# A two-layer attention block with routed experts: a hand-set order of steps, maxima turned by transposes, spreads by shuffles

## The edit

The list of steps becomes a table of 58 rows: 20 steps are cut into finer ones, and each has a place in the order for every image and, where it opens PSUM banks, their numbers. The maxima are written into rows of 32 and turned by two transposes of the matrix engine. In layer 0 ScalarE copies them out and four 32-row matmuls with ones subtract them; in layer 1 VectorE subtracts them from the queries, and the value matmul's padded columns are ones, so that it yields the sums as well, which a VectorE shuffle spreads. The gate's weights are turned in a wider layout and spread by VectorE shuffles; the expert sums get four banks in place of two. TensorE gets 15, 8 and 8 matmuls of zeros in the prologue.

```diff
-STEPS = (("center", 0, 0), ("scale", 0, 1), ("newton", 0, 4), ("project", 0, 6), ("maxima", 0, 9),
...
-SKEW = 10
+PLAN = (
+    ("square", 0, (0, 1, 3, 13), ()),
+    ("var", 0, (2, 4, 7, 20), ((0,), (1,), (2,), (5,))),
...
+    ("scores", 0, (25, 40, 50, 53), ((0, 6), (6, 2), (4, 2), (6, 0))),
+    ("max0", 0, (32, 44, 52, 57), ()),
+    ("max1", 0, (34, 45, 54, 61), ()),
+    ("turn", 0, (38, 56, 60, 66), ((4,), (5,), (5,), (0,))),
+    ("shift", 0, (41, 59, 64, 72), ()),
+    ("again", 0, (43, 63, 70, 81), ((4, 0), (6, 2), (6, 4), (4, 6))),
...
+    ("resid", 1, (185, 187, 202, 207), ()),
+    ("center", 2, (188, 191, 206, 211), ((2,), (1,), (3,), (6,))),
...
+    ("gate", 2, (218, 222, 230, 234), ((7,), (2,), (7,), (2,))),
+    ("logits", 2, (221, 231, 233, 235), ()),
+)
...
-        take(("y", e), 4 + e % 2)
-        take(("w", e), 6 + e % 2)
+        take(("y", 0, e), 4 + e % 4)
...
-                            nc.gpsimd.tensor_scalar(diag[:, b, h, q, :], ident[:, :], mx[:, b, h, q:q + 1], -1.0,
-                                                    ALU.mult, ALU.mult).then_inc(S["diag", l], 1)
...
+            def shift(l, b):
+                key = ("turn", l, b)
+                if l == 0:
+                    filled(act, key)
+                    nc.scalar.activation(mrow[:, b, :], ps(key, 0, T), ACT.Copy, scale=-1.0).then_inc(free(key), 1)
...
+            def shift(l, b):
+                key = ("turn", l, b)
+                if l:
                     filled(dve, key)
...
+                    nc.vector.tensor_tensor(Q2[:, b, :], Q[:, b, 0:T], ps(key, 0, T), ALU.subtract).then_inc(free(key), 1)
+
+            def sums(l, b):
+                key = ("pv", l, b)
+                if l:
+                    filled(dve, key)
+                    nc.vector.stream_shuffle(den[:, b, :], ps(key, 0, T), [D1] * 32).then_inc(spread1, 1)
...
+            def spread(e):
+                nc.vector.stream_shuffle(wc[:, e % 2, :], wT[:, :], [e] * 32).then_inc(shuffled, 1)
...
+            def idle(key, times, lo=0):
+
+                for _ in range(times):
+                    mm(ps(key, lo), still[:, 0:P], still[:, lo:512], start=True, stop=True)
+
+            pe.wait_ge(still_set, 1)
+            idle(("prep_g", 0), 15)
...
+                    if b == 0:
+                        idle(key, 8, T)
...
+                        idle(q, 8)
...
+            def turn(l, b):
...
+                for q in range(KT):
+                    i = nc.tensor.transpose(ps(key, P * q, P * q + P), mx[l][:, b, q, :, :].rearrange("p h c -> p (h c)"), ident[:, :])
+                i.then_inc(full(key), 1)
+
+            def again(l, b):
...
+                if l == 0:
+                    for h in range(H):
+                        mm(bank_of("t", l, b, h)(0, 512).rearrange("p (t q) -> p t q", t=KT), onesr[rows(h), :],
+                           twice(mrow[rows(h), b, :]), start=True, stop=True, skip_group_check=True)
...
-            def spread(e):
...
-                mm(ps(key), w, wT[:, 0, :], start=True, stop=False)
-                mm(ps(key), w, wT[:, 1, :], start=False, stop=True).then_inc(full(key), 1)
```

More of the change, by code:

```diff
@@ L15 @@
 MASKED = -1e30
-STEPS = (("center", 0, 0), ("scale", 0, 1), ("newton", 0, 4), ("project", 0, 6), ("maxima", 0, 9),
[L20 to L23, removed]
-SKEW = 10
-def schedule(images):
-    order = sorted((at + SKEW * b, b, i) for i, (_, _, at) in enumerate(STEPS) for b in range(images))
-    return [(STEPS[i][0], STEPS[i][1], b) for _, b, i in order]
+PLAN = (
+    ("square", 0, (0, 1, 3, 13), ()),
+    ("var", 0, (2, 4, 7, 20), ((0,), (1,), (2,), (5,))),
+    ("ln", 0, (5, 8, 17, 26), ()),
+    ("r", 0, (6, 11, 19, 28), ()),
+    ("r2", 0, (10, 15, 24, 30), ()),
+    ("xr", 0, (9, 14, 23, 31), ()),
+    ("xn", 0, (12, 18, 27, 39), ()),
+    ("project", 0, (16, 29, 35, 46), ((3, 4), (4, 3), (2, 0), (6, 7))),
+    ("q", 0, (21, 33, 37, 48), ()),
+    ("k", 0, (22, 36, 42, 49), ()),
+    ("scores", 0, (25, 40, 50, 53), ((0, 6), (6, 2), (4, 2), (6, 0))),
[4 more added lines that the diff above has]
+    ("again", 0, (43, 63, 70, 81), ((4, 0), (6, 2), (6, 4), (4, 6))),
+    ("exp0", 0, (47, 67, 74, 88), ()),
+    ("exp1", 0, (51, 69, 78, 92), ()),
+    ("den", 0, (55, 75, 85, 98), ((4,), (3,), (0,), (6,))),
+    ("num", 0, (58, 77, 91, 106), ()),
+    ("inv", 0, (62, 80, 95, 111), ()),
+    ("weigh", 0, (65, 83, 100, 115), ()),
+    ("out", 0, (68, 89, 104, 118), ((1,), (1,), (7,), (1,))),
+    ("resid", 0, (71, 93, 107, 122), ()),
+    ("center", 1, (73, 96, 110, 124), ((2,), (1,), (0,), (4,))),
+    ("square", 1, (76, 99, 114, 127), ()),
+    ("var", 1, (79, 102, 116, 130), ()),
+    ("ln", 1, (82, 103, 119, 133), ()),
+    ("r", 1, (84, 105, 121, 135), ()),
+    ("r2", 1, (86, 108, 128, 137), ()),
+    ("xr", 1, (87, 109, 123, 138), ()),
+    ("xn", 1, (90, 112, 132, 139), ()),
+    ("project", 1, (94, 120, 140, 143), ((4, 5), (6, 7), (1, 0), (5, 4))),
+    ("q", 1, (101, 125, 142, 145), ()),
+    ("k", 1, (97, 129, 144, 148), ()),
+    ("scores", 1, (113, 134, 147, 157), ((4, 2), (6, 2), (6, 0), (2, 0))),
+    ("max0", 1, (117, 141, 150, 160), ()),
+    ("max1", 1, (126, 146, 151, 161), ()),
+    ("turn", 1, (131, 152, 155, 164), ((1,), (6,), (7,), (3,))),
+    ("shift", 1, (136, 154, 158, 168), ()),
+    ("again", 1, (149, 159, 167, 174), ((2, 4), (6, 4), (6, 0), (4, 6))),
+    ("exp0", 1, (153, 163, 172, 179), ()),
+    ("exp1", 1, (156, 165, 173, 181), ()),
+    ("num", 1, (162, 170, 180, 184), ((2,), (3,), (0,), (3,))),
+    ("den", 1, (166, 175, 183, 189), ()),
+    ("inv", 1, (169, 176, 186, 193), ()),
+    ("weigh", 1, (171, 178, 190, 197), ()),
+    ("out", 1, (177, 182, 195, 203), ((2,), (1,), (6,), (0,))),
+    ("resid", 1, (185, 187, 202, 207), ()),
+    ("center", 2, (188, 191, 206, 211), ((2,), (1,), (3,), (6,))),
+    ("square", 2, (192, 196, 210, 215), ()),
+    ("var", 2, (194, 199, 214, 219), ()),
+    ("ln", 2, (198, 201, 216, 225), ()),
+    ("r", 2, (200, 205, 220, 227), ()),
+    ("r2", 2, (208, 213, 223, 228), ()),
+    ("xr", 2, (204, 209, 224, 229), ()),
+    ("xn", 2, (212, 217, 226, 232), ()),
+    ("gate", 2, (218, 222, 230, 234), ((7,), (2,), (7,), (2,))),
+    ("logits", 2, (221, 231, 233, 235), ()),
+)
@@ L48, in hybrid_block @@
     L1 = T + P
-    ORDER = schedule(B)
-    SPREAD_AT = [max(e + 3, FT * e) for e in range(E)]
+    ROW = (0, D1)
+    ORDER = [(step, l, b, banks[b] if banks else ()) for _, step, l, b, banks in
+             sorted((place[b], step, l, b, banks) for step, l, place, banks in PLAN for b in range(B))]
     seat, nth, follows = {}, {}, {}
@@ L64, in take @@
             holder[i] = key
[L66 to L79, removed]
-        elif step == "project":
[L81 to L92, removed]
+    take(("prep_g", 0), 0)
+    take(("prep_t", 0), 2, 2)
+    for step, l, b, banks in ORDER:
+        if step in ("center", "var") and banks:
+            take(("norm", l, b), banks[0])
+        elif step == "project":
+            take(("yq", l, b), banks[0])
+            take(("yk", l, b), banks[1])
+        elif step in ("scores", "again"):
+            for p in range(2):
+                take(("s" if step == "scores" else "t", l, b, p), banks[p], 2)
+        elif step == "turn":
+            take(("turn", l, b), banks[0])
+        elif step in ("den", "num") and banks:
+            take(("pv", l, b), banks[0])
+        elif step == "out":
+            take(("o", l, b), banks[0])
         elif step == "gate":
-            place(("logits", l, b), i, i)
-        if (step, l, b) == ("values", 1, 0):
-            place(("shift",), i, ORDER.index(("residual", 1, 0)))
+            take(("logits", l, b), banks[0])
     for k in range(NK):
-        take(("h", k), 2 * (k % 2), 2)
-    take(("gate_t",), 7)
+        take(("h", 0, k), 2 * (k % 2), 2)
+    take(("gate_t", 0), 7)
     for e in range(E):
-        take(("y", e), 4 + e % 2)
-        take(("w", e), 6 + e % 2)
+        take(("y", 0, e), 4 + e % 4)
     with ExitStack() as ctx:
@@ L146, in hybrid_block @@
         Q = sb("q", [P, B, L1])
+        Q2 = sb("q2", [P, B, T])
         K = sb("k", [P, B, L1])
         V1 = sb("v1", [P, B, KT, H, 32])
-        mx = sb("mx", [P, B, H, KT])
-        diag = sb("diag", [P, B, H, KT, P], F32R)
+        mx = [sb(f"mx{l}", [P, B, KT, H, 32]) for l in range(2)]
+        mrow = sb("mrow", [P, B, T], F32R)
         pr = sb("pr", [P, B, H, KT * T])
+        den = sb("den", [P, B, T])
         rden = sb("rden", [P, B, T])
@@ L208, in hybrid_block @@
         stored = sem("stored")
+        zeroed = sem("zeroed")
         consts = sem("consts")
+        padded = sem("padded")
+        still_set = sem("still_set")
         cst = sem("cst")
         stats = sem("stats")
+        link = sem("group_chain")
         gact = sem("gact")
         prep_v = sem("prep_v")
-        prep_g = sem("prep_g")
         prep_a = sem("prep_a")
+        wqk_set = sem("wqk_set")
+        vbias = sem("vbias")
```

(238 more changed lines are left out.)

263 lines of the change are left out of this document (94 added, 169 removed).

## The program it belongs to

```python
x = x + L0(group_norm(x))      # channel RMS norm, 4 heads of 32, softmax over all 256 keys, output projection
t = to_tokens(x)
t = t + L1(layer_norm(t))      # causal attention, 4 heads of 16
t = t + experts(layer_norm(t)) # 8 experts, hidden 256, gelu; the 2 largest gate logits weigh them
x = from_tokens(t, x)
```

## Baseline

| what | before |
|---|---|
| median of 3 runs | 173.94 us (170.26 to 175.24) |
| profiled execution, its own time | 171.89 us |
| its span | 170.2 us |
| TensorE matmuls, busy | 123.1 us (72%) |
| VectorE, busy | 67.1 us (39%) |
| ScalarE, busy | 69.3 us (41%) |
| GpSimd, busy | 40.8 us (24%) |
| TensorE in the chain that ended last | 63% of the span |

### Profiler output for the unedited kernel

How to read it: one execution, slowest core, us unless ns; L and a number is a source line. 1 busy time by engine, 2 the same in 40 slices (tenths; PEclk the granted TensorE clock), 3 DMA queues, 4 the chain that set the end, 5 groups by cost and what they waited for, 6 DMA issues and landing times.

```text
span 170.2 us, 2420 instructions
## 1 busy us (share of the span) xinstructions
PE 123.1 (72%) x886; PEld 64.9 (38%) x886; DVE 67.1 (39%) x201; ACT 69.3 (41%) x126; POOL 40.8 (24%) x95
## 2 busy tenths in 40 slices
PE   0153787877667897968839756745399999999960
PEld 0132444444354565537518526522233233232210
DVE  3652831551771485454473164033263121111111
ACT  3033215047444424652640630440626456555630
POOL 8201070340530390320060050000000083221120
PEclk9999999999978999999996997898559999999998
DMA  3500393000000000000000000000000000000002
GB/s 118 78 2 3 83 216 78 4 0 0 2 0 0 4 0 6 0 4 0 0 0 4 0 0 0 0 4 0 0 2 0 0 0 0 4 0 0 0 0 62
DMA packets 6075, 2.86 MB, mean 17 GB/s; under 512 B 4000, under 2 KB 6064, under 8 KB 6064
## 3 DMA queue, kind: packets, MB, share of 16 engines
q1 hardware_dynamic: 5104, 2.19, 6.2%
q10 hardware_dynamic: 960, 0.52, 1.3%
HBM read 2.45 MB, written 0.26 MB: 16 GB/s over the span
## 4 chain that ended last, share of the span: by engine, by line
PE 63%; DVE 13%; ACT 13%; issue 5%; DMA 3%; POOL 0%; DVEq 0%
PE bank L780 11%; PE bank L791 9%; PE bank L736 8%; PE bank L688 6%; ACT pr L381 5%; PE bank L716 5%; PE bank L642 4%; PE bank L707 4%; PE bank L752 3%; DMA x<-in_x_dram 3%; PE bank L802 2%; DVE xn L504 2%; PE bank L759 2%; PE bank L637 2%; DVE att L537 2%
## 5 line engine op out<-in xcount | busy, mean ns | idle before, releaser
L309 POOL TENSOR_SCALAR diag<-ident,mx 128x128 fp32r<-128x128 f32 x64 | 23.0, 385 | 60.9 <-DVE mx L527 39.0
L381 ACT ACTIVATE pr<-bank 128x1024 f32<-128x1024 f32 (+1 forms) x16 | 13.8, 914 | 31.3 <-PE bank L716 31.3
L406 ACT ACTIVATE hid<-bank,b1c 128x1024 f32<-128x1024 f32 x16 | 17.8, 1112 | 7.2 <-PE bank L780 7.2
L780 PE MATMUL bank<-xn,w_sb 64*128 64x512 f32 x64 | 19.6, 698 | 0.0
L791 PE MATMUL bank<-hid,w_sb 128*64 128x512 f32 x64 | 17.3, 619 | 0.7 <-ACT hid L406 0.7
L609 DVE SCALAR_TENSOR_TENSOR yw<-bank,b2c,wc 128x512 f32<-128x512 f32 x8 | 6.0, 750 | 27.9 <-PE bank L791 22.2
L642 PE MATMUL bank<-sq,avg 128*128 128x256 f32 x24 | 9.9, 498 | 9.1 <-ACT sq L353 9.1
L688 PE MATMUL bank<-k,q 32*128 32x256 f32 (+1 forms) x128 | 10.1, 438 | 3.0 <-ACT pr L381 1.2
L524 DVE TENSOR_REDUCE mx<-bank 128x4 f32<-128x1024 f32 x8 | 9.4, 1219 | 7.1 <-PE bank L688 7.1
L759 PE MATMUL bank<-wgate,xn 128*128 128x8 f32 x16 | 2.9, 288 | 12.3 <-DVE xn L504 12.3
L328 POOL TENSOR_TENSOR acc<-acc,yw 128x512 f32<-128x512 f32 x6 | 7.6, 1269 | 16.0 <-DVE yw L609 15.8
(11 more groups left out here) (143 smaller groups left out, 221.6 us busy)
## 6 DMA issues: line engine op xcount, KB each, us to landing
w_sb<-in_L_ffn_W_dram SPq DMA_DIRECT2D x3, 512.0 KB, 6.6
x<-in_x_dram ACTq DMA_DIRECT2D x1, 256.0 KB, 3.8
x<-in_x_dram SPq DMA_DIRECT2D x1, 256.0 KB, 4.9
bqkv<-in_L_attn_b_qkv_dram SPq DMA_DIRECT2D x12, 0.1 KB, 1.5
wo1t<-in_L_attn_W_out_dram SPq DMA_DIRECT2D x8, 4.0 KB, 1.6
out_dram<-acc SPq DMA_DIRECT2D x1, 128.0 KB, 2.5
out_dram<-acc ACTq DMA_DIRECT2D x1, 128.0 KB, 2.9
wq<-in_L_conv_w_qkv_dram ACTq DMA_DIRECT2D x1, 96.0 KB, 4.4
```

The lines of the kernel that those rows point to most:

```text
L309: nc.gpsimd.tensor_scalar(diag[:, b, h, q, :], ident[:, :], mx[:, b, h, q:q + 1], -1.0, ALU.mult, ALU.mult).then_inc(S["diag", l], 1)
L381: nc.scalar.activation(pr[:, b, 2 * p:2 * p + 2, 0:n], two(key, 0, n), ACT.Exp, scale=SCALE[l]).then_inc(free(key), 1)
L406: nc.scalar.activation(hid[:, k % 3, :, :], two(("h", k)), ACT.Gelu, bias=b1c[:, k:k + 1]).then_inc(free(("h", k)), 1)
L780: i = mm(ps(key, i=s), w1_sb[r, e, P * j:P * j + P], XN[r, 2 * s:2 * s + 2, :].rearrange("p b t -> p (b t)"), start=True, stop=True)
```

## Measured

Run time went down by 28.4%.

| what | before | after |
|---|---|---|
| median | 174.73 us (170.26 to 177.42, 10 runs) | 123.59 us (121.87 to 124.29, 10 runs) |
| profiled execution, its own time | 171.89 us | 127.04 us |
| its span | 170.2 us | 124.0 us |
| up to the first scores of layer 0 | 17.4 us | 19.2 us |
| attention layers and last normalization | 106.6 us | 63.4 us |

The ratio of after to before is 0.716, with a 95% interval of 0.709 to 0.723. The profiled execution of after took 3.5 us more than the median; stages are read from it, times from the medians. Of the 46.2 us between the two spans the attention stage has 43.2.

What follows compares the result with a forecast made beforehand. TensorE was taken as gapless from 124 us and the most frequent link from 15 to 124 us. 172 less 5 (experts) and 11 (attention) is 156; 1 for the order gives 155 us, range 148 to 163.

Steps and rivals of the forecast that it cites:

- The finer order of the table may add or cost a few: Whole kernel: the table's finer step order might add or cost a few us; 1 us gain entered the sum.
- Slow matmuls were counted for the first images only: Early attention: first image's scores took 2.09 us, a later image's 1.08; about 3 us over the first images.
- The spreads leave the path of the experts: Experts, from 124 us: eight gate spreads, each delaying a down-projection 0.65 us, move to VectorE shuffles; 5.3 us less.
- 11 of 15 us of removed work and zero matmuls on the path: Attention stages: 15 us of work goes, part falling where another engine's chain waits anyway, so 11 counted.
- 1.3, 1 and about 0.75 us less an image: Attention: second-layer diagonals 5 us in all, first-layer 32-row subtractions 4, half the second layer's value matmuls 3.
- Zero matmuls, 3 us less up to 1: Prologue: idle matmuls spare slow early work, about 3 us over the first images, less up to 1 if late.
- The way to end slower: Eight image-layers: strict order makes TensorE wait behind loaded VectorE, some 2.5 us each, giving 176 us; slower: chance 0.03.

## Afterwards

### Why the prediction was wrong

The forecast was 155 us, within 148 to 163; the kernel takes 123.6. The direction was right, but the gain was 51 us where the forecast's sum had 17 (from 172 to 155). The main cause is the order of the steps. With the old work in the new order the kernel took 138.8 us against 173.5 before, 34.7 less, of which the zero matmuls may have some 2; with the new work in the old order it took 165.3, 8.2 less. With both changed it is 51.1 less. The same new work costs 165.3 us in the old order and 123.6 in the new, so there the order alone is worth 41.7; the work brings 15.2 us once the order is there (138.8 to 123.6), and 8.2, with the zero matmuls, without it.

- **"The finer order of the table may add or cost a few", with 1 us in the sum.** This is the step that failed: the order brought 34.7 us on the old work and 41.7 on the new. It was priced by nothing, though the trace of before held the room. TensorE was idle for 28.9 of the attention stage's 106.6 us; with the old work in the new order it was idle for 9.2 of 73.0.
- **Slow matmuls were counted for the first images only, about 3 us, and as something that zero matmuls would spare.** The other part of the order's gain is that the same TensorE work became shorter: 77.6 us of busy time in the stage became 63.9 with the old work in the new order. It shows best with the new work, whose matmuls are the same in both orders: 75.0 us busy at a mean granted clock of 0.80 in the old order, 57.5 at 0.99 in the new one. So the gaps cost twice, once as idle time and again because the clock was at its lower level, 1.2 of 2.4 GHz, for part of the work behind them.

  In the kernel before the level fell at 90.2, 103.9 and 117.5 us, each time less than 2 us behind a wait of TensorE of 2.9 to 3.5 us for VectorE's normalization. With the new work in the old order 34.8 of the 75.0 us stood at the lower level; half of that is 17.4, by this estimate all or nearly all of the difference to 57.5. In the kernel before it was 26.3 of the 77.6, so 12 to 13 of the 13.8 us that the new order took off the old work's busy time. The Trainium skill, page "TensorE: Matmul & The Clock Gate", Part 1: The HAM clock gate, says of the clock: "the default state is throttled, and activity releases the throttle." These runs agree: with TensorE idle for 33.2, 30.8, 16.6, 9.2 and 5.9 us of the attention stage, the mean granted clock there was 0.80, 0.83, 0.86, 1.00 and 0.99. The kernel before, idle for 28.9 us, reads 0.92, but its trace has no record of the clock in the stage's first 15 us; with these counted at the lower level, as their durations say, it is 0.85 by an estimate. Over whole executions every run of the new work in the old order had 0.84 to 0.88, and every run of the kernel after 0.94 to 0.98.
- **What of the order does it.** The images' distance by itself is little: the new work in the old coarse steps, with images five places apart in place of ten, took 160.3 us after 165.3, not clear of noise. TensorE's sequence taken from the table, with its banks, and the parts of ScalarE and VectorE in blocks behind it, took 142.2, which is 23.1 less than 165.3. Setting each of these parts at its own place, with TensorE's sequence untouched, gave the last 18.6, down to 123.6. In blocks, 15.4 of TensorE's 16.6 us of idle time in the attention stage were waits for VectorE; at one place two maxima in a row on VectorE held up another image's residual, and TensorE stood for 1.47 us, while in the kernel after the residual runs between the two. How much of the 23.1 us belongs to the numbers of the PSUM banks was not tried, nor how much to the places that the old order was given for turning and subtracting the maxima, behind which TensorE waited 8.4 us.
- **The spreads leave the path of the experts, 5.3 us.** Right: that stage went from 42.9 to 38.1 us, 4.8 less, and with the old spreads in the new order it lasted 42.7.
- **In the attention layers, 11 of 15 us of removed work and zero matmuls on the path.** The number came out, in part by luck. Between the old and the new work in the new order lie 15.2 us, of which the experts have 4.6 (42.7 to 38.1), and the rest, 10.6, falls to the attention stage (9.6 in the traces, 73.0 to 63.4). But the zero matmuls, 2 or 3 of the 15, are in both of these kernels, and of the 9.6 only 6.4 are TensorE's busy time (63.9 to 57.5), the rest idle time that closed. In the old order it was wrong: the new work left the stage at 108.2 us after 106.6, because TensorE's waits, partly new ones for the turned maxima, and the lower clock took what was freed.
- **The pieces of that sum.** The forecast had 1.3, 1 and about 0.75 us less an image. By the rows that it was read from this looks right: a second-layer image went from 2.24 to 0.95 us with its transposes, the first layer's four subtractions from 1.71 to 0.43 before 0.4 for two transposes, the second layer's values and sums from 1.48 to 0.79. But the 2.24 and the 1.71 had been read where the granted clock was 0.61 and 0.50. At 1.00 other images of the kernel before paid about 1.2 (four times 0.30) and 0.93 for the same, so at one clock level the saving is about 0.25 and 0.1 an image, near 1.5 us in all where the forecast had 9. The 1.48 was read at 1.00, and its 0.7 an image, 2.8 in all, came as forecast. Together these are some 4 of the 6.4 us of busy time; where the other 2 come from was not traced. The Trainium skill, page "TensorEngine Tiling (Array Packing)", Tiling Modes, says that tiles operate independently and lists four for 32 rows. The trace agrees: each of the four 32-row matmuls lasts 0.49 us, and all four are through in 0.51; of the chain they take 0.43 us, against 0.93 for four of 128 rows at the same clock.
- **Zero matmuls, 3 us less up to 1.** Without them the kernel took 125.7 us, 2.1 more by the medians, with intervals that touch; the traces show the first scores at 1.93 us in place of 1.15, and 0.3 us left of that by the second scores.
- **The way to end slower, TensorE behind a loaded VectorE, 176 us.** It did not come: VectorE's busy time rose from 67.1 to 74.0 us, 39% to 60% of the span, and TensorE's idle time in the attention stage fell to 5.9 us.

### What to carry to other kernels

When a kernel with several independent chains shows TensorE idle for a quarter of a stage, price a new order by that idle time, and by the busy time at a lower granted clock, before pricing the instructions that are removed. Ask of every row that a price is read from at which clock it stood: four matmuls took 1.71 us at 0.50 and 0.93 at 1.00 in one kernel. Look at the order on every engine: the same TensorE sequence lost 18.6 us when the two engines that feed it did their steps in blocks. Work taken off an engine that waits for others may bring nothing until the order closes the waits: in the old order the attention stage kept its length, 108.2 us after 106.6.

### What was not expected of the hardware

The granted clock's column did not show all slow stretches. TensorE's windows of the kernel before, over the scores of two images:

```profile
29.15:31.24 2.09, 2.09 (x20) 1.00 0.03 8
42.01:43.08 1.07, 1.07 (x20) 1.00 0.00 0
```

The column has 1.00 for both, yet the same matmuls took twice as long in the first. The first record of the clock in this trace stands at 32.2 us, so the 1.00 of the first window is no reading. Without the zero matmuls the first record stands at 20.3 us, and the first image's scores, which begin at 18.7, took 1.93 us. In such a stretch the durations are the witness; that it was the lower clock level is concluded from them, and the DMA share of 0.03 offers no other reason.

A VectorE shuffle of 128 x 512 float32 took 0.735 us in the kernel after, as long as the product with the gate beside it (0.748).
